# A decoder layer with 16 experts: the second product in three one-pass products, and one pair's pieces in two banks

## What was changed

The second product is split: the hidden values and the second weights each become a high part, rounded to the one-pass type, and a low part, the difference. The product is then high x high + high x low + low x high, 24 one-pass products of 256 columns, whose output has the tokens on the partitions, so that `back` and the copy ahead of it go. This is done for the first 128 rows of each expert; the other 32 (`REST`) of four experts (`J`) are gathered and multiplied in four-byte products of their own, `remainder`, after every fourth expert. ScalarE makes the high parts, VectorE the low ones; the second weights have six slots instead of four. For pair 1, pieces 1, 3 and 5 go to bank 4; a few products without use fill TensorE's wait at the first turning of the maxima; one visit of one sequence comes a step later. Attention's tiles and the experts' new tiles share memory.

```diff
+W2R = 6
+REST = CAP - P
+J = P // REST
+NG = E // J
...
         def piece_bank(p, i):
-            return bank[7] if p else bank[2 + i % 2]
+            if p == 0:
+                return bank[2 + i % 2]
+            return bank[4] if p == 1 and i in (1, 3, 5) else bank[7]
+        def hidden_bank(i):
+            n = min(3, FT - 3 * i)
+            return slice(3 * i, 3 * i + n), bank[1 + i][:, 0:n * CAP].rearrange("p (f c) -> p f c", c=CAP)
...
 # gpsimd
             for e in range(E):
                 pool.wait_ge(yo_ok, e + 1)
-                for j in range(2):
-                    pool.indirect_dma_start(
...
+                rows_out(yo[:, e % 2, :], xd[:, e % XR, D + 3:REC], final_out[e % 2])
+                if e % J == J - 1:
+                    g = e // J
+                    pool.wait_ge(yr_ok, g + 1)
+                    rows_out(yr[:, g % 2, :], xr[:, g % 2, D + 3:REC], rest_out[g % 2])
...
 # scalar
+            def w2_high(e, n, of):
+                f = slice(n * FT // of, (n + 1) * FT // of)
...
+                copy(w2_parts[0][:, e % 2, f, :], w2_s[e % W2R][:, f, :]).then_inc(w2_high_ok, 1)
...
             for e in range(E):
-                for i in (0, 2):
+                for i in range(3):
+                    f, hidden_rows = hidden_bank(i)
                     act.wait_ge(h_pe, 3 * e + i + 1)
-                    act.activation(hT[:, 3 * i:3 * i + n, :].rearrange("p f c -> p (f c)"),
-                                   bank[1 + i][:, 0:n * CAP], ACT.Relu).then_inc(h_act, 1)
+                    act.activation(hT_parts[0][:, f, :], hidden_rows[:, :, 0:P], ACT.Relu).then_inc(h_high_ok, 1)
+                if e == 0:
+                    w2_high(1, 0, 2)
+                    w2_high(1, 1, 2)
                 if e + 1 < E:
                     turned(e + 1)
-                act.wait_ge(y_pe, e + 1)
-                copy(yT.rearrange("p k c -> p (k c)"), bank[4][:, 0:KD * CAP]).then_inc(yT_ok, 1)
+                    if e == 0 or e % J == J - 1:
+                        turned_rest((e + 1) // J)
+                if 1 <= e < E - 1:
+                    w2_high(e + 1, 0, 2)
+                    w2_high(e + 1, 1, 2)
...
 # vector
+            def w2_low(e, n, of):
...
+                dve.tensor_tensor(w2_parts[1][:, e % 2, f, :], w2_s[e % W2R][:, f, :],
+                                  w2_parts[0][:, e % 2, f, :].bitcast(F32), ALU.subtract).then_inc(w2_low_ok, 1)
...
             for e in range(E):
+                if e >= 1:
+                    finish(e - 1)
+                    if e % J == 0:
+                        finish_rest(e // J - 1)
                 if 1 <= e < E - 1:
                     normalise(e + 1)
...
-                dve.tensor_scalar(hT[:, 3:6, :].rearrange("p f c -> p (f c)"), bank[2][:, 0:3 * CAP], 0.0, None,
-                                  ALU.max).then_inc(h_dve, 1)
+                for i in range(3):
+                    f, hidden_rows = hidden_bank(i)
+                    dve.wait_ge(h_high_ok, 3 * e + i + 1)
+                    dve.scalar_tensor_tensor(out=hT_parts[1][:, f, :], in0=hidden_rows[:, :, 0:P], scalar=0.0,
+                                             in1=hT_parts[0][:, f, :].bitcast(F32), op0=ALU.max, op1=ALU.subtract
+                                             ).then_inc(h_low_ok, 1)
+                    dve.tensor_scalar(h_rest[:, (e // J) % 2, f, e % J, :], hidden_rows[:, :, P:CAP], 0.0, None, ALU.max
+                                      ).then_inc(h_rest_ok, 1)
...
+                if e + 1 < E:
+                    w2_low(e + 1, 0, 2)
+                    w2_low(e + 1, 1, 2)
...
 # tensor
             def maxima_turned(b, T):
+                pieces_read(*next_piece(T))
+                if b == 0:
+                    stay_warm(WARM_FIRST)
                 pe.wait_ge(s_max, 3 * NU * (b + 1))
-                pieces_read(*next_piece(T))
...
             def turn_slots(e):
                 pe.wait_ge(xdn_ok, e + 1)
                 for k in range(KD):
-                    for j in range(2):
-                        last = pe.transpose(bank[0][:, k * CAP + j * HALF:k * CAP + (j + 1) * HALF],
-                                            xdn[:, j, k * P:(k + 1) * P], ident[0:HALF, 0:HALF])
+                    last = pe.transpose(bank[0][:, k * P:(k + 1) * P], xdn[:, k * P:(k + 1) * P], ident)
...
-            def back(e):
...
             def outward(e):
+                dst = bank[4 + e % 2][:, 0:D]
+                for i in range(3):
+                    rows = range(3 * i, min(3 * i + 3, FT))
+                    pe.wait_ge(h_high_ok, 3 * e + i + 1)
+                    if i == 0:
+                        pe.wait_ge(w2_low_ok, w2_pieces(e + 1))
+                    for f in rows:
+                        for part in range(2):
+                            pe.matmul(dst, hT_parts[0][:, f, :], w2_parts[part][:, e % 2, f, :],
+                                      start=(f == 0 and part == 0), stop=False)
+                    pe.wait_ge(h_low_ok, 3 * e + i + 1)
+                    for f in rows:
+                        last = pe.matmul(dst, hT_parts[1][:, f, :], w2_parts[0][:, e % 2, f, :], start=False,
+                                         stop=(f == FT - 1))
                 last.then_inc(y_pe, 1)
+            def remainder(g):
+                pe.wait_ge(h_rest_ok, 3 * J * (g + 1))
...
+                for f in range(FT):
+                    for j in range(J):
+                        last = pe.matmul(bank[6][j * REST:(j + 1) * REST, 0:D], h_rest[:, g % 2, f, j, :],
+                                         w2_s[(g * J + j) % W2R][:, f, :], start=(f == 0), stop=(f == FT - 1),
+                                         skip_group_check=True)
+                last.then_inc(rest_pe, 1)
...
             for e in range(E):
                 hidden(e)
-                if e >= 1:
-                    back(e - 1)
                 if 1 <= e < E - 1:
                     turn_slots(e + 1)
+                    if e % J == J - 1:
+                        turn_rest((e + 1) // J)
                 outward(e)
                 if e == 0:
                     turn_slots(1)
-            back(E - 1)
+                    turn_rest(0)
+                if e % J == J - 1:
+                    remainder(e // J)
...
+COUNTS = [15 if b == B - 3 else 14 for b in range(B)]
+WARM_FIRST = 12
```

More of the change, by code:

```diff
@@ L138, in decoder_layer @@
         again(0)
[L139 to L144, removed]
+        xd = cut([XR, REC])
+        xr = cut([2, REC])
+        xdn = cut([D])
+        xrn = cut([D])
+        yo = cut([2, D])
+        yr = cut([2, D])
+        w2_extra = (cut([FT, D]), cut([FT, D]))
         cut, again = carver("region_k", 2 * H * PT // 2)
@@ L172, in decoder_layer @@
         xn2 = sb("xn2", [P, 2, TPP, D])
[L173 to L176, removed]
         mx = sb("mx", [P, 2, 2, H])
         mrow = sb("mrow", [H, 2, S], BF16)
[L179 to L189, removed]
         rden = sb("rden", [P, 2, H])
@@ L207, in decoder_layer, with at, pair_of_parts @@
         iota_cap = sb("iota_cap", [P, CAP])
+        with ExitStack() as attention:
+            def at(name, shape, dt=F32):
+                return attention.enter_context(nc.sbuf_tensor(name, shape, dt))
+            xT = at("xT", [P, KD, PT])
+            cT = at("cT", [P, KD, PT])
+            qk = at("qk", [P, G, PT])
+            parts = at("parts", [P, 2, G, PARTS, PT], BF16)
+            xs = at("xs", [P, NT, D])
+            cx = at("cx", [P, TPP, D])
+            with ExitStack() as early:
+                def pair_of_parts(name, width):
+                    return tuple(early.enter_context(nc.sbuf_tensor(f"{name}_{part}", [P, KD, width], F32R))[:]
+                                 for part in ("high", "low"))
+                xT_parts = pair_of_parts("xT", PT)
+                gram_parts = pair_of_parts("gram", D)
+                wv1_parts = pair_of_parts("wv1", D)
+            pT = at("pT", [P, 6, 512])
+            oT = at("oT", [P, 2, NU, S])
+        w2_parts = tuple(stack.enter_context(nc.sbuf_tensor(f"w2_{part}", [P, 2, FT, D], F32R))[:]
+                         for part in ("high", "low"))
+        hT_parts = tuple(stack.enter_context(nc.sbuf_tensor(f"hT_{part}", [P, FT, P], F32R))[:]
+                         for part in ("high", "low"))
+        xdT = sb("xdT", [P, KD, 2 * J, CAP])
+        h_rest = sb("h_rest", [P, 2, FT, J, REST])
         def late_rows(b):
@@ L223, in decoder_layer @@
         w1_in = [sem(f"w1_in{i}") for i in range(WR)]
-        w2_in = [sem(f"w2_in{i}") for i in range(WR)]
+        w2_in = [sem(f"w2_in{i}") for i in range(W2R)]
         xd_in = [sem(f"xd_in{i}") for i in range(XR)]
+        xr_in = [sem(f"xr_in{i}") for i in range(2)]
         final_out = [sem(f"final_out{i}") for i in range(2)]
+        rest_out = [sem(f"rest_out{i}") for i in range(2)]
         id_in, wv_in, th_in = sem("id_in"), sem("wv_in"), sem("th_in")
@@ L352, in _ @@
             sp.wait_ge(o1_pe, NT)
```

(120 more changed lines are left out.)

76 lines of the change are left out of this document (56 added, 20 removed).

## The program it belongs to

```python
x = x + retention(layernorm(x))
x = x + cross_attention(layernorm(x), ctx)           # 16 heads of 16, causal
# experts: D = 256, E = 16, hidden 1024, C = int(1.25 * 2048 / 16) = 160
tokens = layernorm(x).reshape(-1, D)
probs = softmax(tokens @ gate_w.T); expert_idx = argmax(probs)
dispatch = einsum('tec,td->ecd', sec_mask, tokens)    # the first C tokens of each expert
h = relu(einsum('ecd,edh->ech', dispatch, w1))
expert_out = einsum('ech,ehd->ecd', h, w2)
x = x + einsum('tec,ecd->td', combine_weights, expert_out)
```

## Baseline

| | before |
|---|---|
| median of three runs | 434.85 us |
| the profiled execution, its own time | 436.13 us |
| its span in the profile | 434.2 us |
| mean granted clock of TensorE, share of full speed | 0.981 |
| TensorE products busy | 399.4 us, 92% |
| TensorE weight loads busy | 335.8 us, 77% |
| VectorE busy | 228.2 us, 53% |
| ScalarE busy | 151.3 us, 35% |
| GpSimd busy | 144.0 us, 33% |
| HBM read, written | 43.04 MB, 9.51 MB |

### Profiler output for the unedited kernel

The page is one execution under the profiler, slowest core; times in us unless marked ns, Lnnn a source line. Parts: engine busy times, 40 slices in busy tenths (PEclk is TensorE's granted clock), DMA queues, the critical chain, the costliest instruction groups (busy, mean ns, idle before and its releaser), DMA issues.

```text
span 434.2 us, 8377 instructions
## 1 busy us (share of the span) xinstructions
PE 399.4 (92%) x3246; PEld 335.8 (77%) x3246; DVE 228.2 (53%) x626; ACT 151.3 (35%) x315; POOL 144.0 (33%) x232
## 2 busy tenths in 40 slices
PE   8899999878999899989898889999999999999990
PEld 8798678536756676567665568999999999999990
DVE  3779775877568877787886355121322222223110
ACT  3222331325655566545565642212121121212110
POOL 4547321123325555344544625111112211111221
PEclk9999999989999999999999889999999999999997
DMA  7960163736014710173000135599987877871000
GB/s 229 348 146 0 63 171 106 245 85 188 24 48 113 215 43 25 53 218 100 26 26 29 47 115 165 178 381 390 334 269 240 282 237 237 267 261 43 11 20 8
DMA packets 53303, 64.97 MB, mean 150 GB/s; under 512 B 5244, under 2 KB 48173, under 8 KB 53264
## 3 DMA queue, kind: packets, MB, share of 16 engines
q1 hardware_dynamic: 50096, 60.09, 43.8%
q0 software_dynamic: 2304, 3.85, 2.8%
q10 hardware_dynamic: 864, 0.50, 0.4%
HBM read 43.04 MB, written 9.51 MB: 121 GB/s over the span
## 4 chain that ended last, share of the span: by engine, by line
PE 77%; DVE 13%; ACT 3%; issue 3%; DMA 2%; SPq 1%; POOL 1%; ACTq 0%; DVEq 0%; POOLq 0%
PE bank L1424 16%; PE bank L1400 16%; PE bank L1135 7%; PE bank L1221 4%; PE bank L1274 2%; PE bank L1051 2%; PE bank L1061 2%; DVE mx L818 2%; PE bank L1166 2%; PE bank L1200 2%; PE bank L1141 2%; PE bank L1154 2%; PE bank L1412 2%; PE bank L1131 2%; DVE parts L792 2%
## 5 line engine op out<-in xcount | busy, mean ns | idle before, releaser
L516 POOL DMA_INDIRECT out_dram<-region_q x32 | 29.4, 917 | 125.6 <-DVE region_q L986 120.7
L463 POOL TENSOR_SCALAR_AFFINE_SELECT pT<-pT 128x256 f32<-128x256 f32 (+1 forms) x96 | 47.0, 496 | 57.4 <-ACT pT L594 56.0
L594 ACT ACTIVATE pT<-bank 128x512 f32<-128x512 f32 x96 | 55.9, 595 | 20.1 <-PE bank L1200 10.4
L995 DVE TENSOR_SCALAR region_q<-bank 128x480 f32<-128x480 f32 x16 | 10.5, 657 | 80.3 <-PE bank L1400 80.3
L535 ACT ACTIVATE region_q<-bank 128x320 f32<-128x320 f32 (+1 forms) x40 | 18.7, 470 | 92.1 <-PE bank L1424 59.7
L818 DVE TENSOR_REDUCE mx<-bank 128x2 f32<-128x512 f32 x64 | 42.3, 682 | 2.9 <-PE bank L1166 2.7
L1424 PE MATMUL bank<-region_q,region_k 128*128 128x160 f32 x256 | 36.4, 300 | 0.0
L1400 PE MATMUL bank<-region_q,region_k 128*128 128x160 f32 x256 | 36.1, 299 | 0.0
L1400 PEld LDWEIGHTS bank<-region_q,region_k 128*128 128x128 f32 x256 | 35.2, 190 | 0.0
L661 ACT ACTIVATE region_q<-bank 128x480 f32<-128x480 f32 (+1 forms) x32 | 16.1, 504 | 54.7 <-PE bank L1400 54.7
L1424 PEld LDWEIGHTS bank<-region_q,region_k 128*128 128x128 f32 x256 | 35.0, 190 | 0.0
(11 more groups left out here) (189 smaller groups left out, 843.2 us busy)
## 6 DMA issues: line engine op xcount, KB each, us to landing
region_k<-in_L_ffn_w_dram SPq DMA_DIRECT2D x16, 1024.0 KB, 6.8
region_w<-in_L_ffn_w_dram SPq DMA_DIRECT2D x8, 1024.0 KB, 6.4
region_v<-in_L_ffn_w_dram SPq DMA_DIRECT2D x8, 1024.0 KB, 5.6
region_q<-parts SPq DMA_DIRECT2D x48, 128.0 KB, 2.4
region_k<-parts SPq DMA_DIRECT2D x48, 128.0 KB, 2.5
slots<-blank SPq DMA_DIRECT2D x1, 2600.0 KB, 14.8
region_q<-slots SPq DMA_DIRECT2D x16, 162.5 KB, 4.7
cx<-in_ctx_dram SPq DMA_DIRECT2D x4, 512.0 KB, 4.7
```

What stands on the lines that cost most here:

```text
L463: pool.affine_select(out=view, in_=view, compare_op=ALU.is_ge, fill=0.0, base=0, pattern=[[0, heads], [1, P]], channel_multiplier=-1).then ...
L516: pool.indirect_dma_start(out=out_rows, out_offset=bass.IndirectOffsetOnAxis(ap=xd[:, e % XR, j, D + 3:REC].bitcast(U32), axis=0), in_=yo[ ...
L594: act.activation(pT[:, n % 6, :], bank[2 + n % 2], ACT.Exp, scale=1.0 / D ** 0.5).then_inc(exp_ok, 1)
```

## On the chip

New time over old: 0.958, so faster.

| | before | changed |
|---|---|---|
| median | 434.92 us (4 runs, 434.79 to 437.12) | 418.69 us (4 runs, 417.71 to 419.53) |
| span of the profiled execution | 434.2 us | 416.7 us |
| mean granted clock of TensorE | 0.981 | 0.989 |
| TensorE products busy | 399.4 us, 92% | 382.5 us, 92% |
| VectorE busy | 228.2 us, 53% | 277.6 us, 67% |

The ratio is 0.958, 95% interval 0.954 to 0.962: 16.2 us less by the medians.

What follows compares the result with a forecast made beforehand. TensorE was taken to bound the experts' stage. About -0.6 us an expert (-10 over 16), -2 at the tail, +1 for the first expert and -1 in attention made about -12: 423 us, range 415 to 430.

Steps and rivals of the forecast that it cites:

- The second product: Experts' stage: 24 one-pass products of 256 columns take about 3.0 us an expert, 1.4 less than the four-byte ones.
- The remainder: Each expert's 32 rows over 128: eight four-byte products of 256 columns at 0.146 us, adding 1.2 us an expert.
- the forecast's way to a slower kernel: The remainder's four strips do not overlap, adding 2.4 us an expert and ending at 461 us; chance of slower 0.05.
- VectorE and ScalarE under TensorE: Experts' stage: VectorE takes 6.3 us an expert, under TensorE's 8.8, ScalarE less; neither should set the pace.
- The first expert: Start of the experts' stage: the first expert's turned remainder costs perhaps 1 us.
- The tail: Kernel's end: copy and turning back go, one scatter of 0.91 us instead of two follows the last addition; -2 us.
- one turning back: Experts' stage: turning back, 0.44 us an expert, goes; at the end it also leaves the tail.
- The attention stage: Attention, before the experts: two banks for one pair give perhaps 1 us back.

## Review

### Why the prediction came true, and where its sum was off

The prediction was 423 us, range 415 to 430, and faster with a chance of 0.90; the kernel takes 418.69 us against 434.92.

**The cause.** TensorE sets the pace of the experts' stage, and the change takes work from it: the 15 experts after the first take 127.2 us instead of 141.7, 14.6 of the 17.5 us by which the profiled spans differ. Two things do that. The new layout, with tokens on the partitions, needs no turning back; with it alone, and the second product still in four-byte products, these 15 experts took 136.0 us and the kernel 424.33 us. The one-pass products take the second product from 3.45 us in that kernel to 2.87, which gives the other 8.8 us in the stage. Between the two profiles 4.3 us of them are left, because the one-pass kernel starts its first expert 4.7 us later there; but the four-byte kernel's profile is of its fastest run, with no fall of the clock before the experts, and by the medians, 424.33 against 418.69, 5.6 us are left. The pieces in two banks, alone on the kernel before, gave a ratio of 0.994 (interval 0.991 to 0.998), 2.4 us; the one-pass product without them took 422.74 us.

**The second product: right.** About 3.0 us for the 24 products was forecast from 0.126 us for the same shape in the retention; they take 2.87, 0.120 each. The Trainium skill, in "FP8 and Floating Point Precision", section "TensorE Precision Notes", says that true float32 goes through the array in four passes; the trace agrees in kind, since a four-byte product of 256 columns took 0.431 us where a one-pass one took 0.120, 3.6 times.

**The remainder: right in kind, too dear.** The mis-sized term. The eight products of an expert's last 32 rows, four experts in four column strips, were taken as 8 x 0.146 = 1.2 us an expert, scaled by columns from the weighing of attention; four experts took 3.63 us, 0.91 each, so 16 experts cost 4.2 us less than forecast. The weighing stands in 32 short bursts of 16 records, each with a last record (0.28 us in the mean) that no other of its kind overlaps; the remainder is 64 records on end. Without these last records the weighing gives (28.1 - 32 x 0.28) / 256 = 0.075 us a product, 0.100 scaled to 256 columns, and the remainder, less its last record of 0.38 us, (3.63 - 0.38) / 32 = 0.102. By this estimate the ends of the bursts were scaled up with the rest; no run tried it. That the remainder is this cheap hangs on the order of the loops: with the strips one after the other it took 11.45 us and the kernel 450.14 us, 31 us more. This was the forecast's way to a slower kernel, put at 461 us; in size it came out near, and it needed only two loops exchanged. The Trainium skill, in "TensorE: Matmul & The Clock Gate", section "Part 3: Packing small matmuls — row/col tiling", says that products whose outputs lie in different 32-partition strips run side by side; the 3.63 us against 11.45 agree.

**VectorE and ScalarE under TensorE: right.** VectorE was put at 6.3 us an expert, under TensorE's 8.8; it is busy for 78.5 us in a stretch of 128 us of the stage, 61%, which is 5.2 us of the 8.5 that an expert takes, and TensorE is idle there for 0.74 us. In the kernel that makes no high and low parts VectorE drops to 24.9 us of a stretch of 136 us and the stage gets longer, not shorter.

**The first expert: right.** One microsecond was put down for turning the gathered rows of the first remainder. From its first product to the second expert's it takes 9.05 us instead of 9.74; its second product alone is 1.5 us shorter, so 0.8 us went to waiting for these rows and turning them.

**The tail: right, too small.** Two microseconds were forecast for the copy, the turning back and one scatter less; the tail went from 10.6 to 6.9 us. From the last product to the addition it is 1.2 us less, from the addition to the first scatter 0.4, the second scatter 1.2, and from the end of the scatters to the end of the span 1.0 (5.6 to 4.6 us). The last was in no term of the sum. The sum also counts one turning back twice, some 0.4 us: the last expert's is in the 16 of the stage and again in the tail.

**The attention stage: wrong sign.** One microsecond of gain was put down for the two banks, and the first expert comes 1.5 us later. In a second profile of the changed kernel it came at 273.0 us, 0.9 later than before. The step left out that the first expert's weight parts are made in the midst of the seventh sequence's scores. The timeline of VectorE in the changed kernel there (start us, us, engine, line, operation):

```profile
209.46 0.68 DVE L936 TENSOR_TENSOR w_low<-region_w,w_high 128x512 fp32r<-128x512 f32 x1
210.06 0.68 DVE L898 TENSOR_REDUCE mx<-bank 128x4 f32<-128x512 f32 x1
210.67 0.68 DVE L902 TENSOR_REDUCE mx<-bank 128x2 f32<-128x512 f32 x1
211.26 0.24 DVE L945 RECIPROCAL rden<-bank 128x16 f32<-128x16 f32 x1
211.54 0.42 DVE L946 TENSOR_TENSOR o_n<-bank,rden 128x256 f32<-128x256 f32 x1
211.88 0.81 DVE L936 TENSOR_TENSOR w_low<-region_w,w_high 128x512 fp32r<-128x512 f32 x1
```

VectorE has no gap, and its work for attention stands behind the parts. TensorE's waits in that stretch, changed (206 to 219 us) and then before (207 to 218 us), in total, times, longest:

```profile
PE bank L1388 <- DVE o_n L946: 1.7, 1, 1.7
...
PE bank L1388 <- DVE slot_u L1016: 1.2, 1, 1.2
```

```profile
PE bank L1262 <- DVE o_n L846: 1.2, 1, 1.2
...
PE bank L1262 <- DVE slot_u L916: 0.3, 1, 0.3
```

The same two waits grow by 1.4 us. The other half of the 3 us is the clock. The stretch itself, changed and then before (stretch and length, busy of PE, PEld, DVE, ACT, POOL, then clock, DMA share, GB/s):

```profile
206.55:218.90 12.35, 9.46 (x78) 7.07 (x75) 9.72 (x23) 6.33 (x14) 5.75 (x9) 0.86 0.07 23
```

```profile
207.90:217.30 9.40, 7.89 (x78) 6.07 (x75) 7.09 (x19) 5.17 (x12) 5.32 (x9) 1.00 0.09 30
```

As many records of products, 78, keep TensorE busy for 1.6 us longer, at a granted share of 0.86 instead of 1.00. In the changed kernel the share is 0.57 between 213 and 217 us, behind the longer waits: from 206 to 213 us TensorE had been busy for 4.1 us of 7. All four traces with the parts there show 0.86 and 12.3 to 12.4 us, all four without them 1.00 and 9.4 us. That the waits bring the fall is suggested by this and not shown by itself. Yet with the parts moved 24 steps later the kernel took 418.81 us against 418.74, so this is a cost of the stretch and no proven cost of the total.

**The banks do what the diff says, and lose much of it again.** The first maxima are turned 2.7 us earlier (86.7 against 89.4 us with the pieces alone). In the trace of that kernel the granted clock then falls to 0.79 between 104 and 112 us, a mixture of the two levels (1.2 and 2.4 GHz), after having been 1.00; the kernel before has a fall of the same size earlier, 0.79 between 88 and 96 us. At the second turning of the maxima, with only the kernel before behind its fall, the lead is 4.0 us (104.8 against 108.8); at the third, when each has had one, it is 0.9 (128.4 against 129.3). So the two falls cancel, and what else took 1.8 of the 2.7 us is not shown. The kernel with the four-byte product in the new layout has no such fall anywhere and is 1.7 us ahead of the one with the pieces alone at the third turning. Which of the kernels shows a fall there was not the same in two profiles of one and the same changed kernel, so it is not a trait of the change.

The clock has a second part in it that is not explained. The stretch from 250 to 272 us, the end of attention, in the changed kernel and then in the one with the one-pass product alone:

```profile
250.00:272.00 22.00, 17.77 (x186) 14.10 (x179) 12.20 (x60) 6.90 (x20) 8.73 (x14) 1.00 0.42 139
```

```profile
250.00:272.00 22.00, 18.48 (x164) 13.99 (x163) 9.42 (x43) 7.16 (x18) 7.54 (x14) 0.92 0.40 142
```

Both kernels with the pieces in one bank show 0.92 there; of the six traces with two banks five show 1.00 and the sixth, with the parts later, 0.87 between 260 and 272 us. The kernel with one bank and the one-pass product takes 39.5 us from the last maxima to the first expert, the changed one 36.9. So a good part of what the pieces are worth on top of the one-pass product lies in this closing stretch and not where the banks are used. It is not one profile alone: the share of the clock granted over the whole span is 0.980 to 0.985 in the four runs with one bank and the one-pass product and 0.989 to 0.992 in the four of the changed kernel, and the share not granted times the span, an estimate, is 7.8 us against 3.9, as much as the 4.1 us between their medians. Why the banks of the second pair should bear on the clock 150 us later stays open.

Together: -12 as forecast, less 4.2 for the remainder, 2.1 for the second product (16 x 0.13), 1.7 for the tail, and 2.5 back for the attention stage, makes -17.5, as the spans differ; the medians differ by 16.2, because the profiled execution of before was 1.2 us slower than its median. The mechanism held, but the wrong sign in attention hid 2.5 of the 8.0 us by which the other terms were too small: that much of the closeness is luck.

### What to carry to other kernels

Where TensorE sets the pace, count a product in passes times columns over all that it brings with it: here the layout that saved the turning back gave 5.8 us in the stage and the 3.7 us of the tail (6.9 us with it alone, instead of 10.6), beside 8.8 us for the cheaper passes. Products with 32 columns of weights are cheap only if neighbours in the queue go to different strips; look at the order of the loops before the count. And when work moves to engines with room on average, look where in their queues the first piece of it lands: four pieces of 0.7 us in VectorE's queue made that stretch 3 us longer, half by waits and half by a lower granted clock, though the total did not change when they were moved. And before a gain of 1 or 2 us is put down to an edit, compare the granted clock of the two profiles, stretch by stretch.

### What the runs showed of the hardware that was not expected

Strips in turn are not wholly serial: 64 records took 11.45 us, where 64 at 0.216 (3.45 us for 16 records with full weights) would be 13.8, and the timeline shows the next strip's first records starting among the last of the one before (432.55 us, where the strip before has its last start at 433.19). And a granted clock below 1.00 came and went in the attention stage, among runs of one kernel, with a weight that can hide gains of this size: the kernel without any fall was 1.7 us ahead of one with it at the third turning of the maxima, and 78 records of the same stretch kept TensorE busy for 9.46 us at a share of 0.86 and for 7.89 at 1.00.
